# A sequential windowed attention with an expert layer on one core: the order of products, flag and scores within a scan block

## The chip, the cores and the metric

The kernel runs on one core of a Trainium2 chip. The metric is device time in microseconds (us) of one execution, as the median of the runs; lower is better.

## What is computed

The input is `x` of 4 sequences, 2048 steps, 256 features. The first part is a recurrence: each step attends over a window of the last 64 values plus one zero row, and its result enters the window for the next steps.

```python
def step(buf, q_i):
    ki = jnp.concatenate([buf, jnp.zeros((B, 1, D), feature.dtype)], axis=1)
    scores = jnp.einsum('bwd,d->bw', q_i[:, None, :] * ki, w2_w) + w2_b[0]
    alpha = jax.nn.softmax(scores, axis=1)
    v_i = jnp.einsum('bwd,bw->bd', ki, alpha)
    return jnp.concatenate([buf[:, 1:, :], v_i[:, None, :]], axis=1), v_i
_, vs = jax.lax.scan(step, init_buf, qs)
y = jnp.tanh(v_local) * feature + feature
x = _layernorm(x + _layer_norm(y, ln_g, ln_b))
```

The second part routes each row to 2 of 8 experts with a capacity, applies a two-layer network, sums, and normalises again. The change does not touch that part.

## The kernel before

Every value of the recurrence is a mixture of the 64 initial rows of its sequence. So the scan carries coefficients over these rows (64 numbers a step, `Ct`) and scores against them (`sblk`), never values. It works in blocks of 32 steps, `n` from 2 to 63, all 4 sequences side by side on 128 partitions. Within a block the steps depend on each other, and the kernel solves this by sweeps: each sweep takes the rows of the last one (`X`: 32 scores, 64 coefficients and a column of ones) and multiplies them with the exponentials of the scores (`Ein`).

A sweep `k` (six of them, `FIXED`) does this. TensorE makes two products with the same weights: `weigh_b` (97 columns: the rows, and the sum of the exponentials in the last column) and `weigh_a` (132 columns: the scores laid out for the next exponentials, with the sum in one column too; not in the last sweep). To both it has added constants by `const_a` and `const_b` (the part of the rows outside the block, kept in `Apart` or `Asb`). VectorE takes the reciprocal of the sum (`inverse`, L1130) and scales the rows (`scale_rows`, L1134); ScalarE takes the exponential of the scores with that reciprocal as its scale (`weights`, L953). Then the next sweep can begin.

Behind the sweeps comes the check. TensorE turns the coefficients (`turn_coefs`), VectorE compares them with those of the sweep before (`compare`: difference, its maximum L1141, coefficient copy to `Ct`, flag bit L1145), TensorE sums the flag bits (`flag_sum`), VectorE casts the sum to an integer (`flag_out`, L1154), and TensorE, VectorE and ScalarE each load it into a register (`load_flag`: L658, L1158, L959). While it is not zero, a loop makes two more sweeps and checks again.

The next block is prepared beside the sweeps, in slots behind a sweep's constants on TensorE: the window scores (`prep_window`) whose maximum VectorE takes (`prep_max`) and from which POOL makes shifts in three operations (`shifts`: L400, L402, L404, the last writes `Dn`); the shift products (`prep_shift`), the key scores of the older half of the window (`prep_old0`), zero rows (`prep_zero`, which wait for the exponential of the old scores, L942) and the constants (`prep_const`, copied to `Apart` by ScalarE). Behind the check, `old1_scores` makes the key scores of the newer half, which need the new `Ct`, and `first_const` the constants of sweep 0.

The finished rows of earlier blocks pass a second chain beside all this: `values` (TensorE), `tanh` (ScalarE), `ln_y`, `ln_stats`, `norm_y` (VectorE), `inv_std`, `ln_affine`, `ln_residual` (POOL), `norm_x1` (ScalarE), `keep_x1` (POOL), `turn_rows` and `logits` (TensorE), `logits_out` (ScalarE).

The order on each engine is written out by hand in that engine's `scan_block`; engines meet only at semaphores, and an instruction that waits holds up all that follow on its engine. In a few lines, with the sweeps' slots before:

```python
for k in range(1, FIXED):            # TensorE, sweeps
    wait x_done, e_done; weigh_b(k); weigh_a(k); const_a(k + 1); const_b(k + 1)
    # k == 1: prep_window, logits    k == 2: prep_shift    k == 3: prep_old0
    # k == 4: prep_zero              k == 5: prep_const
turn_coefs; turn_rows; old1_scores; flag_sum; first_const; values 0 and 1; load_flag
```

## Time and profile before

| | us |
|---|---|
| median of the runs | 2172.58 |
| lowest and highest | 2172.54, 2178.97 |
| the profiled execution | 2180.42 |
| its span from the first to the last instruction | 2178.6 |
| mean granted TensorE clock in it | 0.884 |

The page of the profile gives TensorE busy for 78% of the span, VectorE 50%, POOL 33% and ScalarE 29%. "Granted clock" is the share of full speed that TensorE was given: 1.00 is 2.4 GHz, 0.50 is 1.2 GHz. Times inside the trace count from the first instruction. The preparation of the scores comes first, then the scan, then routing and the experts.

### The profile page before, as it was taken

The page shows a single profiled execution, that of the slowest core. Times are in us where ns is not written, and L with a number is a line of the kernel's source. Part 1 is how long each engine was busy: PE and PEld are TensorE (multiplying, and loading weights), DVE is VectorE, ACT ScalarE, POOL GpSimd, SP SyncE. Part 2 cuts the span into 40 slices and gives each one's busy share as a digit, 9 for nine tenths or more (in the row PEclk, how much of TensorE's full clock was granted, in tenths as well). Part 3 has the DMA queues.
Part 4 walks back from the last instruction along what each step waited for, and adds up shares of the span by engine and source line. Part 5 has one row for each costly group of instructions (what it writes and reads, how often), then busy time and mean ns, then how long its engine had stood idle before and what let it go on. Part 6 is the DMA issues. An engine that isn't in the chain of part 4 may idle for free.

```text
span 2178.6 us, 39706 instructions
## 1 busy us (share of the span) xinstructions
PE 1699.1 (78%) x12019; PEld 1422.5 (65%) x12019; DVE 1082.9 (50%) x3216; ACT 638.8 (29%) x1503; POOL 722.4 (33%) x1170
## 2 busy tenths in 40 slices
PE   5588888888888888888667999999989999991000
PEld 4477776667767676777545788788878787881000
DVE  2133345554454544444486554445554555444665
ACT  3422233332232323323201433344433443340000
POOL 1112234443343434333303232312231323105786
PEclk9878699999898989899578999999999999996555
DMA  5500000000000000000000121212121221105444
GB/s 132 145 8 1 10 10 10 10 10 10 10 10 10 10 10 10 0 10 10 20 0 27 42 78 49 79 49 78 44 83 46 82 78 46 51 21 159 138 124 129
DMA packets 81658, 100.42 MB, mean 46 GB/s; under 512 B 16985, under 2 KB 71074, under 8 KB 81442
## 3 DMA queue, kind: packets, MB, share of 16 engines
q1 hardware_dynamic: 69282, 65.75, 9.7%
q0 software_dynamic: 12288, 33.57, 5.4%
q8 instruction: 46, 0.75, 0.1%
q14 instruction: 42, 0.34, 0.1%
HBM read 65.74 MB, written 33.56 MB: 46 GB/s over the span
## 4 chain that ended last, share of the span: by engine, by line
PE 64%; issue 13%; DVE 9%; POOL 9%; ACT 3%; DMA 1%; ACTq 0%; POOLq 0%; DVEq 0%; SPq 0%
PE bank L507 62%; POOL wbuf L485 5%; DVE h_low L1372 2%; ACT h_high L1046 1%; DVE stat L1114 1%; ACT Ein L953 1%; POOL Dn L404 1%; DVE Ct L1143 1%; POOL shift_b L402 1%; POOL col L400 1%; DVE w_low L1360 1%; PE bank L841 1%; ACT arena L903 1%; DVE col L1163 1%; DVE col L1130 1%
## 5 line engine op out<-in xcount | busy, mean ns | idle before, releaser
L507 PE MATMUL bank<-w_both,h_high 128*128 128x512 f32 x1024 | 371.6, 404 | 29.6 <-DVE h_low L1372 17.4
L1051 ACT ACTIVATE arena<-bank,b1T 128x512 f32<-128x512 f32 x256 | 176.6, 690 | 553.4 <-PE bank L507 553.0
L1372 DVE TENSOR_TENSOR h_low<-arena,h_high 128x512 fp32r<-128x512 f32 x256 | 203.0, 805 | 234.9 <-ACT h_high L1046 234.8
L460 POOL DMA_INDIRECT stage<-x_rows,slot_token x128 | 139.6, 1090 | 521.4 <-PE bank L841 390.7
L507 PE MATMUL bank<-w_both,h_low 128*128 128x256 f32 x1024 | 290.1, 283 | 0.0
L507 PEld LDWEIGHTS bank<-w_both,h_high 128*128 128x128 f32 x1024 | 195.6, 191 | 79.7 <-DVE h_low L1372 22.6
L953 ACT ACTIVATE Ein<-bank,col 128x128 f32<-128x128 f32 x322 | 118.4, 368 | 427.5 <-PE bank L507 392.7
L507 PE MATMUL bank<-X,Ein 128*128 128x97 f32 (+1 forms) x1140 | 221.5, 316 | 25.0 <-ACT Ein L953 25.0
L1130 DVE RECIPROCAL col<-bank 128x1 f32<-128x1 f32 x384 | 64.8, 169 | 282.8 <-PE bank L507 273.5
L507 PE MATMUL bank<-dT_high,w_high 128*128 128x512 f32 x512 | 200.5, 392 | 5.1 <-POOL w_both L453 3.5
L507 PE MATMUL bank<-dT_high,w_low 128*128 128x512 f32 x512 | 200.6, 392 | 2.7 <-issue 2.7
L507 PE MATMUL bank<-dT_low,w_high 128*128 128x512 f32 x512 | 200.3, 391 | 0.0
L507 PEld LDWEIGHTS bank<-w_both,h_low 128*128 128x128 f32 x1024 | 197.3, 193 | 0.0
L507 PEld LDWEIGHTS bank<-X,Ein 128*128 128x128 f32 x1140 | 172.2, 213 | 36.8 <-ACT Ein L953 32.0
L507 PE MATMUL bank<-R,Eold 128*128 128x132 f32 x744 | 154.3, 322 | 51.9 <-issue 51.9
L371 POOL TENSOR_TENSOR vare<-mv,cst 128x1 f32<-128x1 f32 x128 | 24.3, 190 | 504.4 <-DVE mv L1116 504.4
L485 POOL DMA_INDIRECT wbuf<-expert_out,slot_get x128 | 131.6, 1028 | 117.0 <-DMA expert_out<-orow 78.9
L507 PEld LDWEIGHTS bank<-R,Eold 128*128 128x128 f32 x744 | 119.3, 219 | 74.9 <-issue 69.3
L507 PE MATMUL bank<-Asb,cst 128*128 128x97 f32 (+1 forms) x940 | 159.1, 292 | 2.0 <-issue 2.0
L1046 ACT CAST h_high<-arena 128x512 fp32r<-128x512 f32 x256 | 153.3, 611 | 0.0
L507 PEld LDWEIGHTS bank<-Asb,cst 128*128 128x128 f32 x940 | 145.4, 215 | 3.7 <-issue 3.7
L1382 DVE TENSOR_TENSOR orow<-bank,b_sb 128x256 f32<-128x256 f32 x128 | 54.0, 422 | 148.5 <-PE bank L507 148.5
(174 smaller groups left out, 2925.1 us busy)
## 6 DMA issues: line engine op xcount, KB each, us to landing
wbuf<-in_L_ffn_w SPq DMA_DIRECT2D x16, 1024.0 KB, 8.2
expert_out<-orow SPq DMA_DIRECT2D x32, 512.0 KB, 2.9
stage<-in_L_attn_feature SPq DMA_DIRECT2D x64, 128.0 KB, 2.5
x_rows<-xs SPq DMA_DIRECT2D x16, 512.0 KB
out<-stage SPq DMA_DIRECT2D x64, 128.0 KB, 2.6
xs<-x_rows SPq DMA_DIRECT2D x8, 512.0 KB, 8.2
stage<-x_rows,slot_token POOLq DMA_INDIRECT x128, 2.8
wbuf<-expert_out,slot_get POOLq DMA_INDIRECT x128, 2.9
```

What stands on the lines that cost most here:

```text
L371: pool.tensor_tensor(vare[:, i:i + 1], mv[:, i, 1:2], const("eps"), ALU.add).then_inc(ln_ve[i], 1)
L400: pool.tensor_scalar(mxb, mx, 0.0, w2b_sb[:], ALU.max, ALU.add).then_inc(win_maxb, 1)
L402: pool.tensor_scalar(shift_b[:], mask_b[:], mxb, None, ALU.subtract).then_inc(shift_ready, 1)
L460: pool.indirect_dma_start(stage[j % 2][:, t, :], None, x1d, bass.IndirectOffsetOnAxis(ap=slot_token[:, n:n + 1], axis=0), bounds_check=NT ...
L485: pool.indirect_dma_start(gat[j % NR][:, k, :], None, ffn, bass.IndirectOffsetOnAxis(ap=slot_get[:, k, j:j + 1], axis=0), bounds_check=SLO ...
L507: return pe.matmul(o, l, r, start=start, stop=stop, **kw)
L953: act.activation(Ein[k % 2][:].rearrange("p (b i) -> p b i", b=B), ps_na[k % 2][:, 0:AB].rearrange("p (b i) -> p b i", b=B)[:, :, 0:S], AC ...
L1046: act.copy(h_high[:, m, :], h_raw[:, m, :]).then_inc(h_rounded, 1)
L1051: act.activation(h_raw[:, m, :], ps_h[m % len(ps_h)][:], ACT.Relu, bias=b1T[:, bass.ds(e, 1), m:m + 1].rearrange("p o m -> p (o m)")).then ...
L1130: v.reciprocal(rz, ps_nb[k % 2][:, COL_1:COL_1 + 1]).then_inc(recip_done, 1)
L1372: v.tensor_tensor(h_low[:, m, :], h_raw[:, m, :], h_high[:, m, :].bitcast(F32), ALU.subtract).then_inc(h_ready, 1)
L1382: v.tensor_tensor(orow[s % 2][:, t, :], ps_o[t % 2][:, D:2 * D], b2_sb[:, bass.ds(u * 2 + p, 1), :].rearrange("p o d -> p (o d)"), ALU.add ...
```

## The change

It reorders work within a scan block, and moves three operations.

- In a sweep `weigh_a` is issued ahead of `weigh_b`, and the reciprocal reads the sum in the score product (except in the sweeps that make none); ScalarE no longer waits for that product itself.
- `prep_window` and `prep_max` come first in a block. `prep_shift`, `prep_old0` and `prep_zero` each move one sweep ahead; `prep_const` is split between sweeps 4 and 5; `logits` go from sweep 1 to sweep 4.
- Behind the check `first_const` and `flag_sum` come ahead of `old1_scores`; the flag bit ahead of the coefficient copy, the cast ahead of the row copy.
- `values` are made one block later, half in sweep 5 and half behind `old1_scores`, and no longer in each pass of the loop; `tanh`, `ln_y`, `ln_stats`, `norm_y`, `ln_affine` and `ln_residual` follow with changed places.
- The copy of the old scores' rows goes from VectorE to ScalarE. The flag's sum and the newer key scores get other places in PSUM.

```diff
-        ps_flag = ps_z[0:1, W + E:W + E + 1]
+        ps_flag = ps_na1[0:1, 200:201]
-        ps_old1n = ps_misc[:, 416:416 + S]
+        ps_old1n = ps_z[:, 0:S]
...
@@ gpsimd @@
             def scan_block(n, p):
-                if row(n, 2):
-                    inv_std(0, n - 2)
                 if scanned(n + 1):
                     shifts(n)
                 if row(n, 3):
+                    ln_affine(n - 3)
+                    ln_residual(n - 3, row(n, 4))
                     inv_std(1, n - 3)
                 if scanned(n + 2):
                     fetch_s0(n + 2, p)
                 if row(n, 2):
-                    ln_affine(n - 2)
+                    inv_std(0, n - 2)
                 if row(n, 3):
                     keep_x1(n - 3)
-                if row(n, 2):
-                    ln_residual(n - 2, row(n, 3))
...
@@ tensor @@
             def sweeps(n, p, prep):
...
+                if prep:
+                    prep_window(n, 1 - p)
                 pe.wait_ge(r1_ready, c)
                 pe.wait_ge(e1_ready, c)
+                weigh_a(0, Eold[1][:], R[slot])
                 weigh_b(0, Eold[1][:], R[slot])
-                weigh_a(0, Eold[1][:], R[slot])
...
-                    weigh_b(k, Ein[(k + 1) % 2][:], X[(k + 1) % 2])
                     if k < FULL:
                         weigh_a(k, Ein[(k + 1) % 2][:], X[(k + 1) % 2])
+                    weigh_b(k, Ein[(k + 1) % 2][:], X[(k + 1) % 2])
...
-                    if k == 1:
+                    if k == 1 and prep:
+                        prep_shift(n)
+                    if k == 2 and prep:
+                        prep_old0(n, 1 - p, 1 - p)
+                    if k == 3 and prep:
+                        prep_zero(n)
+                    if k == 4:
                         if prep:
-                            prep_window(n, 1 - p)
+                            prep_const_a(n, 1 - p)
                         if row(n, 4):
                             logits(n - 4)
-                    if k == 2 and prep:
-                        prep_shift(n)
-                    if k == 3 and prep:
-                        prep_old0(n, 1 - p, 1 - p)
-                    if k == 4 and prep:
-                        prep_zero(n)
-                    if k == 5 and prep:
-                        prep_const(n, 1 - p)
+                    if k == 5:
+                        if prep:
+                            prep_const_b(1 - p)
+                        hold(pe, "pe", th_done, n - 1)
+                        values(n - 1, 1 - p, 0)
 
             def next_start(n, p, prep, c):
 
+                if prep:
+                    pe.wait_ge(apart_ready, n)
+                    first_const()
+                flag_sum(c)
                 if prep:
                     old1_scores(n, 1 - p, c + 1)
                 else:
                     hold(pe, "pe", ct_ready, c + 1)
-                flag_sum(c)
-                if prep:
-                    first_const()
-                hold(pe, "pe", th_done, n)
-                values(n, p, 0)
-                values(n, p, 1)
...
                 next_start(n, p, prep, c)
+                values(n - 1, 1 - p, 1)
                 pe.reg_mov(left, PAIRS)
                 load_flag(c)
...
@@ scalar @@
-            def prep_old0(nb):
+            def prep_old0(nb, slot):
                 act.wait_ge(old0_all, nb)
                 act.activation(Eold[0][:], ps_old, ACT.Exp).then_inc(e0_ready, 1)
+                hold(act, "act", old0_psum, nb)
+                act.copy(R[slot][:, W:GX], ps_old0n).then_inc(r0_ready, 1)
...
                 for k in range(FULL):
                     act.wait_ge(recip_done, t0 + k + 2)
-                    act.wait_ge(a_psum, te + k + 1)
                     weights(k)
...
                     if k == 1:
-                        tanh(n - 1, checks(act, n, extra))
-                    if k == 2:
-                        if prep:
-                            prep_zero(n, 1 - p)
+                        tanh(n - 2)
+                    if k == 2 and prep:
+                        prep_zero(n, 1 - p)
+                    if k == 3 and prep:
+                        prep_old0(n, 1 - p)
+                    if k == 4:
                         if row(n, 4):
                             logits_out(n - 4)
-                    if k == 3 and prep:
-                        prep_old0(n)
-                    if k == 4 and row(n, 3):
-                        norm_x1(n - 3)
+                        if row(n, 3):
+                            norm_x1(n - 3)
...
@@ vector @@
             def inverse(k, t):
-                v.reciprocal(rz, ps_nb[k % 2][:, COL_1:COL_1 + 1]).then_inc(recip_done, 1)
+                z_sum = ps_na[k % 2][:, S:S + 1] if k != 5 and k != 7 else ps_nb[k % 2][:, COL_1:COL_1 + 1]
+                v.reciprocal(rz, z_sum).then_inc(recip_done, 1)
...
                 v.tensor_reduce(dmax, dif[:], AX.X, ALU.max, apply_absolute_value=True).then_inc(dmax_got, 1)
+                v.wait_ge(dmax_got, c)
+                v.tensor_scalar(dgt, dmax, TOL, None, ALU.is_gt).then_inc(dmax_ready, 1)
                 v.wait_ge(ct_psum, c)
                 v.tensor_copy(Ct[0:W, p, :], ps_ct).then_inc(ct_ready, 1)
-                v.wait_ge(dmax_got, c)
-                v.tensor_scalar(dgt, dmax, TOL, None, ALU.is_gt).then_inc(dmax_ready, 1)
...
+                if prep:
+                    prep_max(n)
                 for k in range(FIXED):
-                    v.wait_ge(b_psum, t0 + k + 1)
-                    inverse(k, t0 + k)
+                    if k < FULL:
+                        v.wait_ge(a_psum, te + k + 1)
+                        inverse(k, t0 + k)
+                        v.wait_ge(b_psum, t0 + k + 1)
+                    else:
+                        v.wait_ge(b_psum, t0 + k + 1)
+                        inverse(k, t0 + k)
                     scale_rows(k, X[k % 2] if k < FULL else R[p]).then_inc(x_done, 1)
                     if k == 0:
...
-                        if row(n, 2):
-                            ln_stats(n - 2, 0, y)
+                        if row(n, 3):
+                            norm_y(n - 3)
                     if k == 1 and prep:
-                        prep_max(n)
+                        prep_shift(n, 1 - p)
                     if k == 2:
-                        if prep:
-                            prep_shift(n, 1 - p)
-                        if row(n, 3):
-                            ln_stats(n - 3, 1, z)
-                    if k == 3 and row(n, 2):
-                        norm_y(n - 2)
+                        ln_y(n - 2)
+                    if k == 3 and row(n, 3):
+                        ln_stats(n - 3, 1, z)
                     if k == 4:
-                        if prep:
-                            prep_old0(n, 1 - p)
-                        ln_y(n - 1)
+                        ln_stats(n - 2, 0, y)
                 c = checks(v, n, extra)
                 compare(c, p)
+                flag_out(c)
                 if prep:
                     old1_rows(p, c + 1)
-                flag_out(c)
```

## Rows read from the trace of the kernel before

**Rows 1.** Busy time by stretches: from:to, length, busy and count by engine, clock, DMA.

```profile
core 0: us, PE busy (x) PEld busy (x) DVE busy (x) ACT busy (x) POOL busy (x), PEclk, DMA share, GB/s
483.38:510.61 27.23, 22.64 (x233) 19.03 (x232) 13.92 (x59) 8.65 (x29) 10.99 (x26) 1.00 0.00 0
523.99:572.25 48.26, 42.58 (x347) 36.43 (x347) 20.71 (x88) 13.07 (x43) 16.50 (x39) 0.79 0.00 0
536.00:537.00 1.00, 0.08 (x1) 0.11 (x1) 0.00 (x0) 0.00 (x0) 0.00 (x0) 0.50 0.00 0
112.47:1060.40 947.93, 807.45 (x7370) 682.39 (x7369) 440.93 (x1853) 272.59 (x877) 337.92 (x797) 0.90 0.02 8
1060.40:1088.00 27.60, 9.38 (x45) 6.17 (x46) 12.49 (x29) 6.01 (x15) 9.95 (x23) 0.52 0.06 20
```

**Rows 2.** Timeline of a block's sweeps: start, duration, engine, line, operation, count, idle before.

```profile
509.70 0.69 PE L507 MATMUL bank<-R,Eold 128*128 128x97 f32 x4 [1.14 <-issue]
...
511.10 0.64 PE L507 MATMUL bank<-X,Ein 128*128 128x97 f32 x4
...
512.09 0.32 PE L507 MATMUL bank<-Ct,sblk 64*32 64x64 f32 x8
...
512.80 0.69 PE L507 MATMUL bank<-X,Ein 128*128 128x97 f32 x4
...
513.56 0.37 ACT L953 ACTIVATE Ein<-bank,col 128x128 f32<-128x128 f32 x1 [1.08 <-PE bank L507]
...
514.47 0.38 PE L507 MATMUL bank<-cst,shift_b 128*4 128x128 f32 x2 [0.55 <-POOL Dn L404]
...
514.83 0.72 PE L507 MATMUL bank<-X,Ein 128*128 128x97 f32 x4
...
516.70 0.27 ACT L942 ACTIVATE Eold<-bank 128x128 f32<-128x128 f32 x1
516.86 0.52 PEld L507 LDWEIGHTS bank<-X,Ein 128*128 128x128 f32 x4 [0.55 <-ACT Ein L953]
...
517.70 0.49 PE L507 MATMUL bank<-zrow,zexp 4*128 4x132 f32 x2
...
518.44 0.36 PE L507 MATMUL bank<-X,Ein 128*128 128x97 f32 x2
```

**Rows 3.** The same timeline behind that block's last sweep, to the next block.

```profile
518.64 0.42 PE L507 MATMUL bank<-R,Eold 128*128 128x132 f32 x2
...
518.98 0.46 PE L507 MATMUL bank<-zrow,zexp 4*128 4x97 f32 x2
...
519.37 0.46 PE L507 MATMUL bank<-R,Eold 128*128 128x97 f32 x2
...
519.59 0.22 DVE L1141 TENSOR_REDUCE col<-dif 128x1 f32<-128x64 f32 x1
...
520.55 0.66 PE L507 MATMUL bank<-sblk,Ct 68*128 68x128 f32 x10 [0.39 <-DVE Ct L1143]
...
521.02 0.20 PE L507 MATMUL bank<-cst,col 128*1 128x1 f32 x2
...
521.15 0.69 PE L507 MATMUL bank<-Apart,cst 128*128 128x132 f32 x4
...
521.38 0.14 DVE L1154 CAST flag<-bank 1x1 int32<-1x1 f32 x1
...
521.76 0.64 PE L507 MATMUL bank<-init,Ct 64*32 64x128 f32 x16
...
523.08 0.69 PE L507 MATMUL bank<-R,Eold 128*128 128x97 f32 x4 [0.67 <-issue]
```

**Rows 4.** Loads of the flag, whole run, then a block: count, ns, first and last start.

```profile
L658 PEldq TENSOR_LOAD <-flag x68: 298/302/486, 125.3 to 1061.5; - x68
...
L658 PEldq TENSOR_LOAD <-flag x1: 303/303/303, 508.2 to 508.2; - x1
...
L1158 DVEq TENSOR_LOAD <-flag x1: 301/301/301, 507.8 to 507.8; - x1
```

**Rows 5.** The y product over the whole run: lowest, median and highest ns.

```profile
L1109 DVE SCALAR_TENSOR_TENSOR y<-th,xs x64: 414/812/815, 99.6 to 1064.7; 128x256 f32<-128x256 f32 x64
```

More of the change, by code:

```diff
@@ L647, in prep_zero, with prep_const_a @@
                 mm(a[:, :, 0:S], ident, const("mask_in").rearrange("p (b i) -> p b i", b=B), start=False, stop=False)
-            def prep_const(nb, slot):
+            def prep_const_a(nb, slot):
                 pe.wait_ge(r0_ready, nb)
@@ L653, in prep_const, with prep_const_b @@
                 mm(ps_a[:, AB:ALEN], zexp[W:AUG, :], zrow[W:AUG, :], stop=False)
+            def prep_const_b(slot):
                 mm(ps_a[:, AB:ALEN], Eold[0][:], R[slot][:], start=False).then_inc(const_psum, 1)
@@ L758, in scan_block @@
                     pe.wait_ge(e_done, te1 + 2)
+                    weigh_a(0, Ein[1][:], R[p])
                     weigh_b(0, Ein[1][:], R[p])
-                    weigh_a(0, Ein[1][:], R[p])
                     const_b(1, Asb)
@@ L784, in _ @@
             prep_zero(1)
-            prep_const(1, 0)
+            prep_const_a(1, 0)
+            prep_const_b(0)
             old1_scores(1, 0, 1)
             first_const()
-            pe.wait_ge(th_done, 1)
-            values(1, 1, 0)
-            values(1, 1, 1)
             for n in range(2, 4):
@@ L799, in _ @@
             for n in range(NT, NT + 4):
+                if row(n, 1):
+                    hold(pe, "pe", th_done, n - 1)
+                    values(n - 1, 1, 0)
+                    values(n - 1, 1, 1)
                 if row(n, 4):
@@ L992, in scan_block @@
                     act.wait_ge(recip_done, act.snap(extra) + (n - 1) * FIXED + 2)
-                    act.wait_ge(a_psum, act.snap(extra) + (n - 1) * FULL + 2)
                     weights(6)
@@ L1017, in _ @@
                     rows_out(n - 4)
-                if row(n, 1):
-                    tanh(n - 1, checks(act, n, extra))
+                if row(n, 2):
+                    tanh(n - 2)
                 if row(n, 4):
@@ L1208, in scan_block @@
                     t1 = v.snap(extra) + (n - 1) * FIXED
+                    if prep:
+                        v.wait_ge(r1_ready, checks(v, n, extra) + 1)
                     scale_rows(5, R[p]).then_inc(x_again, 1)
-                    v.wait_ge(a_psum, v.snap(extra) + (n - 1) * FULL + 1)
-                    v.wait_ge(e_done, v.snap(extra) + (n - 1) * FULL + 2)
+                    v.wait_ge(a_psum, v.snap(extra) + (n - 1) * FULL + 2)
+                    inverse(6, t1)
                     v.wait_ge(b_psum, t1 + 1)
-                    inverse(6, t1)
                     scale_rows(6, X[0]).then_inc(x_done, 1)
@@ L1242, in _ @@
             for n in range(NT, NT + 3):
+                if row(n, 3):
+                    norm_y(n - 3)
                 if row(n, 2):
-                    ln_stats(n - 2, 0, y)
+                    ln_y(n - 2)
                 if row(n, 3):
@@ L1247, in _ @@
                 if row(n, 2):
-                    norm_y(n - 2)
-                if row(n, 1):
-                    ln_y(n - 1)
+                    ln_stats(n - 2, 0, y)
             done = [0]
```

15 lines of the change are left out of this document (4 added, 11 removed).

## The prediction, made from these rows

> **What bounds the kernel now.** I read the busy time by stretches first. The scan takes 947.9 of the 2178.6 us of the profiled execution, and behind it 27.6 us of draining rows [rows 1]. Blocks come in pairs of 27.23 us at the granted clock of 1.00 (2.4 GHz), so 13.61 us each, 62 of them in the code. All counted engines leave idle time in it, so the scan is bound by a chain. 68 loads of the flag by TensorE [rows 4] mean 62 blocks and 6 extra passes of the loop.
>
> Then I read one block in order of time, as starts of TensorE's groups. The six sweeps start at 509.70, 511.10, 512.80, 514.83, 516.86 and 518.44 [rows 2]: slots of 1.40, 1.70, 2.03, 2.03 and 1.58 us, in sum 8.74. What a sweep needs by itself: the Ein activation starts 0.76 after the sweep (512.80 to 513.56), lasts 0.37, and the next sweep can start 0.05 later, so 1.18 us [rows 2]. All slots but the first are longer because of what stands in them: in sweep 1 the window scores and the logits (from 512.09 to 512.80, 0.71), in sweep 2 the wait for POOL's Dn (the row of 514.47 names it, idle 0.55), in sweep 3 a VectorE that is late with the reciprocal, in sweep 4 the zero rows (517.70 to 518.44, 0.74) [rows 2].
>
> Behind the last sweep lie 4.64 us, from 518.44 to the next block's 523.08. The flag is cast until 521.52, 3.08 behind the sweep's start; 1.56 more pass until TensorE multiplies again, 0.67 of them idle for "issue", which is the load of the flag, its branch and register work [rows 3]. At the end of an odd block the loop's branch comes on top. This tail is a third of the block, and the sum below gets nearly all its gain there.
>
> **The change part by part.** Durations are of rows, in us of one block.
>
> *Product order.* ScalarE's exponentials need the score product and the reciprocal of its sum; both now come from the product issued first. The reciprocal waited for the 97-column product, now for the 132-column one, so little moves: the activation's start stays about 0.76 behind the sweep. It loses one wait of its own, which no row here prices alone; I bound the effect by 0 and -0.1 per sweep and take 0.
>
> *Slots.* Sweep 0 stays 1.40. Sweep 1: its products and constants hold TensorE 0.99 (511.10 to 512.09), then the shift group 0.36 (514.47 to 514.83): 1.35 instead of 1.70 [rows 2]. The shift chain, from window scores to the shift group, takes 2.38 (512.09 to 514.47). The scores now start the block, some 0.24 to 0.3 ahead of sweep 0, and the slot for the shift opens 0.3 + 1.40 + 0.99 = 2.69 later: the wait is covered, by 0.3. Without that cover each tenth that POOL or VectorE is late costs a tenth. Sweep 2: 0.99, then the key scores of the old block, 0.47 to 0.60 (520.55 to 521.02, or to 521.15): 1.46 to 1.59, I take 1.50, instead of 2.03 [rows 2, 3]. Sweep 3 gets a **new wait**: the zero rows now stand there, and they need the exponential of the old weights, which ScalarE issues behind this very sweep's Ein. That exponential ends at 516.97, 0.11 behind the start of the sweep that its Ein released [rows 2]. So 1.18 + 0.11, some 0.1 until TensorE wakes, and the zero rows' 0.74: 2.13, against 2.03. Queued behind that wait on TensorE stands sweep 4, the next on the chain. Sweep 4: 0.84 for products and one constant (516.86 to 517.70), then 0.34 and 0.39 of the constants of the old block (518.64 to 518.98 to 519.37), in sum 1.57, and the logits [rows 2, 3]. Window scores (now ahead of sweep 0, with nothing beside them) and logits keep their 0.71 wherever they stand [rows 2]. Sum: 1.40 + 1.35 + 1.50 + 2.13 + 1.57 + 0.71 = 8.66 instead of 8.74. **The sweeps gain 0.08**; bounds by the key scores, the 0.1 per sweep and the wake-up: -0.2 to +0.4.
>
> *Tail.* The old block's last constant product stood 0.93 behind the sweep's start (518.44 to 519.37); it now stands 0.20 behind it (as 518.64) because the rest moved ahead, so the copy that the first constants need can be sooner by up to 0.73, less what ScalarE has yet to do there (logits copy and normalised row, now in front of it). The flag bit follows the reduction (ends 519.81, 1.37 behind the sweep) by its own 0.14, no longer by the coefficient copy: 1.55 [rows 3]. In front of the flag's sum stand now the first constants, 0.4 to 0.61 (521.15 to 521.76), no longer the key scores, which had waited for the coefficients until 520.55 [rows 3]. So the sum starts 1.95 to 2.55 behind the sweep, against 2.58 (521.02). The cast ended 0.50 after that; with the row copy no longer in front of it I take 0.40 to 0.50. The cast ends at 2.35 to 3.05 instead of 3.08: a gain of 0.03 to 0.73; I take 0.7, nearest to the early end, since nothing that remains in front needs the key scores. Then the load: TensorE's stands at 508.2, VectorE's at 507.8 for the same cast [rows 4], because the value products (0.64 from 521.76) are in TensorE's queue ahead of it [rows 3]. Half of them go to sweep 5 under the scaling of the last rows, half stay. I take 0.3 of the 0.4, bounds 0 and 0.4. **The tail gains 1.0**, bounds 0 to 1.1. Key scores, ScalarE's exponential and the row copy now run under the load; they take less than the 1.56 behind the cast [rows 3]. VectorE's own load now waits for the row copy; it was ready 0.4 before TensorE's.
>
> *VectorE and ScalarE.* The statistics (sweep 2) no longer stand ahead of a reciprocal that waits; they go to sweeps 3 and 4, whose slots of 2.13 and about 2 cover them. In sweep 2 the y product enters. It takes 0.41 to 0.81 [rows 5]. From the scaling (done before Ein, 1.13 behind the sweep) to the next reciprocal (some 0.4 into the next sweep) there are 1.50 + 0.4 - 1.13 = 0.77: barely covered, price 0.04.
> By the Trainium skill, page "SBUF — State Buffer", section "SBUF: two separate sides", a VectorE operation with two SBUF inputs and a GpSimd operation exclude each other for the whole instruction; the trace agrees as far as the same product takes 0.41 and 0.81 [rows 5]. By that rule y could wait for a whole POOL operation and cost more than 0.04 here; the sum would lose an estimated 0.3 a block.
>
> *Sum.* 0.08 + 1.0 = 1.08 a block, times 62 = 67 us. The 6 extra passes have the same tail: 6. The rows now take their three steps one after the other instead of side by side while the scan drains (27.6 [rows 1]); I take +5, bounds 0 and +10. In sum -68.
>
> *Clock.* The clock fell while TensorE waited for the flag: 0.50 (1.2 GHz) in 536 to 537, with TensorE busy 0.08 of 1 us [rows 1]. The three blocks around one such fall take 48.26 us at a mean of 0.79, against 40.84 for three at 1.00: 7.4 a fall [rows 1]. Over the scan the mean is 0.90. The falls come at long intervals because the pairs repeat almost alike; with shorter blocks that pattern goes, and I can't place the new falls. Work gets denser, the wait for the flag stays: I take two falls more, +15, bounds -30 (four falls fewer than now) and +45 (six more).
>
> So 2180.4 (the profiled execution) - 68 + 15 = 2127.4. The median of the runs, 2172.6, lies 7.8 below the profiled execution, so **2120 us**.
>
> **The rivals.**
> *More comes through* (0.15): sweeps at their best bound, no more falls. 62 x 1.5 = 93 and 7 more, so about 2075. For it: each gain in the sweeps is bounded by rows with idle time in them.
> *Little comes through* (0.15): the load of the flag still queues behind key scores and values on TensorE, VectorE is late in sweep 3 and the shift chain just misses its slot: 0.3 to 0.5 a block, 19 to 31 us, so 2145 to 2160 with the clock's share. For it: three covers of 0.3 or less.
> *Nothing is gained* (0.05): the new wait in sweep 3 and the window scores, bare at the block's start, take all that the tail gives: about 2172.
> *Slower, by the clock* (0.10): its place is the flag's wait. With the pairs no longer alike, it falls every few blocks. Price 7.4 a fall; from 9 falls more the 68 are spent, with 14 it is 2180.4 - 68 + 104 - 7.8, some 2208.
> By the Trainium skill, page "TensorE: Matmul & The Clock Gate", section "What's actually happening", the slow clock is the default and activity releases it; the fall in 536 to 537 agrees [rows 1]. That rule alone would make a wait that stays as long a danger for every block.
> Against it: the stretch behind the last sweep gets more work per us than before, not less.
>
> **How the numbers follow.** My forecast (2095 to 2145 by its bounds) has 0.55. Faster by over 0.3% (6.5 us, about what a measurement of this kernel can tell from no change): 0.55 + 0.15 + 0.15 = 0.85. Same 0.05, slower 0.10. The range leaves out the slower case and the outer parts of both neighbours: 2070 to 2160.
>
> **What would show it.** Right: blocks of about 12.5 us at clock 1.00; the flag's cast 0.7 sooner behind the last sweep and ahead of the key scores' row copy; TensorE's load at VectorE's or sooner; the wait for Dn gone, and a new idle of TensorE in sweep 3 that ends with ScalarE's old weights. Wrong: slots 1 and 2 as long as before, released by POOL or VectorE; a cast that ends no sooner; a mean clock in the scan under 0.8.

## The result, and the profile after

The changed kernel takes 2160.8 us (median; 2150.4 to 2163.7) beside 2176.2 us for the kernel before on the same chip: ratio 0.9927, 95% interval 0.9902 to 0.9953. It is faster by 15.4 us (0.7%), not by the 53 that were forecast, and 0.8 us outside the range. The profiled execution took 2162.2 us against 2180.4. Ratios leave out executions more than 1.5% longer than the fastest of their kernel, which matters most for the kernel before with a padded sweep 3: 5 of its 10, the profiled one among them.

First the busy time by stretches of the changed kernel, with the columns of [rows 1]: the scan, the scan behind the early blocks (from block 8 on), one block without any low clock (block 13), two neighbouring microseconds of another block's flag wait, and the 1.5 us around a load of the flag.

```profile
core 0: us, PE busy (x) PEld busy (x) DVE busy (x) ACT busy (x) POOL busy (x), PEclk, DMA share, GB/s
110.20:1033.67 923.47, 827.74 (x7221) 701.96 (x7220) 413.76 (x1771) 268.08 (x930) 336.16 (x783) 0.87 0.03 9
237.09:1033.67 796.58, 719.82 (x6319) 611.79 (x6318) 361.30 (x1540) 237.28 (x827) 306.32 (x713) 0.87 0.03 9
311.49:324.32 12.83, 11.37 (x118) 9.49 (x117) 6.88 (x29) 4.32 (x17) 5.52 (x13) 1.00 0.00 0
293.50:294.50 1.00, 0.14 (x8) 0.00 (x0) 0.05 (x1) 0.00 (x0) 0.00 (x0) 1.00 0.00 0
294.50:295.50 1.00, 0.78 (x10) 0.64 (x11) 0.23 (x1) 0.00 (x0) 0.00 (x0) 0.58 0.00 0
394.00:395.50 1.50, 0.93 (x18) 0.50 (x18) 0.34 (x2) 0.28 (x1) 0.00 (x0) 1.00 0.80 280
```

And the same stretch from block 8 on in the kernel before:

```profile
260.78:1050.12 789.34, 672.16 (x6327) 568.38 (x6327) 381.59 (x1597) 238.58 (x770) 302.07 (x714) 0.93 0.03 9
```

A block at full clock became shorter, as forecast: 12.83 us where an odd block of before takes 13.85 (the pair's 27.23 of [rows 1] less the even block's 13.38 of [rows 2, 3]). But the 55 blocks from block 8 on take 796.6 us, 7 more than the 789.3 of before. The granted clock explains it: its mean there fell from 0.93 to 0.87. With two levels, 1.00 and 0.50, that is 26% of the stretch at the low one instead of 14%. In the clock's records the falls in this stretch (changes from 1.00 to 0.50) are 47 instead of 10. The whole net gain lies ahead of block 8, where each block makes a second pass: 21 us less (148.3 to 126.9 us), again with less low clock (70 to 35 us).

The timeline of block 13, the one without low clock, from its first sweep to the next block's. It answers to [rows 2, 3]:

```profile
310.51 0.66 PE L505 MATMUL bank<-R,Eold 128*128 128x132 f32 x4
...
311.90 0.61 PE L505 MATMUL bank<-X,Ein 128*128 128x132 f32 x4
...
312.89 0.38 PE L505 MATMUL bank<-cst,shift_b 128*4 128x128 f32 x2
...
313.26 0.69 PE L505 MATMUL bank<-X,Ein 128*128 128x132 f32 x4
...
314.30 0.82 DVE L1113 SCALAR_TENSOR_TENSOR y<-th,xs 128x256 f32<-128x256 f32 x1
...
314.78 0.69 PE L505 MATMUL bank<-X,Ein 128*128 128x132 f32 x4
...
315.31 0.17 DVE L1135 RECIPROCAL col<-bank 128x1 f32<-128x1 f32 x1 [0.19 <-PE bank L505]
...
315.77 0.27 ACT L948 ACTIVATE Eold<-bank 128x128 f32<-128x128 f32 x1
...
316.14 0.46 PE L505 MATMUL bank<-zrow,zexp 4*128 4x132 f32 x2 [0.23 <-issue]
...
316.86 0.59 PE L505 MATMUL bank<-X,Ein 128*128 128x132 f32 x4
...
318.70 0.44 PE L505 MATMUL bank<-X,Ein 128*128 128x97 f32 x2
...
320.18 0.15 DVE L1148 TENSOR_SCALAR col<-col 128x1 f32<-128x1 f32 x1
...
320.76 0.19 PE L505 MATMUL bank<-cst,col 128*1 128x1 f32 x2
...
320.99 0.15 DVE L1159 CAST flag<-bank 1x1 int32<-1x1 f32 x1 [0.46 <-PE bank L505]
...
321.50 0.42 PE L505 MATMUL bank<-init,Ct 64*32 64x128 f32 x8
321.64 0.19 DVE L1154 COPY R<-bank 128x32 f32<-128x32 f32 x1 [0.50 <-PE bank L505]
...
323.00 0.32 PE L505 MATMUL bank<-Ct,sblk 64*32 64x64 f32 x8 [1.08 <-issue]
...
323.33 0.66 PE L505 MATMUL bank<-R,Eold 128*128 128x132 f32 x4
```

The slots of sweeps 0 to 4 are 1.39, 1.36, 1.52, 2.08 and 1.84 us. Dn no longer shows as a wait in front of the shift group (312.89). In sweep 3 the zero rows start 0.10 behind the end of ScalarE's old weights (315.77 + 0.27 to 316.14). The cast ends at 321.14, 2.44 behind the last sweep's start, where [rows 3] had 3.08.

The last row but one is the place of the falls: all 47 start 1.0 to 2.5 us behind the start of a load of the flag by TensorE. TensorE idles 1.08 us in the flag's wait, and in the microsecond from 293.50 on (the same wait in another block) it is busy for 0.14; the clock is still 1.00 there and falls in the next. The timeline of that place: the four products that take 0.66 in block 13 (323.33) take 1.18.

```profile
294.72 0.44 PE L505 MATMUL bank<-Ct,sblk 64*32 64x64 f32 x8 [1.08 <-issue]
295.09 1.18 PE L505 MATMUL bank<-R,Eold 128*128 128x132 f32 x4
```

The loads of the flag in the changed kernel, as [rows 4]: TensorE's over the whole run, TensorE's and VectorE's in block 13, and TensorE's in the block whose 1.5 us stand above. Columns: count, lowest, median and highest ns, first and last start.

```profile
L658 PEldq TENSOR_LOAD <-flag x68: 298/302/1032, 121.7 to 1043.4; - x68
L658 PEldq TENSOR_LOAD <-flag x1: 302/302/302, 321.6 to 321.6; - x1
L1163 DVEq TENSOR_LOAD <-flag x1: 305/305/305, 321.8 to 321.8; - x1
L658 PEldq TENSOR_LOAD <-flag x1: 905/905/905, 394.6 to 394.6; - x1
```

There are 68 again, so the same 6 extra passes. TensorE's load now stands 0.2 ahead of VectorE's instead of 0.4 behind it. New is the highest value: every fourth block the load takes 0.9 us instead of 0.30. In that block the row store is under way (280 GB/s from 394.00 to 395.50); it is issued every four blocks:

```profile
393.37 0.36 SPq L323 DMA_DIRECT2D x_rows<-xs  x1
```

In the kernel before, the store is issued at 410.75 and the load stands at 413.1 and takes 303 ns: the transfer is ending. The change brought the load into it, in 15 blocks, at 0.6 us each (TensorE's idle time there is 1.29 instead of 0.68).

### The profile page after: what moved, and what is told of

The parts are those of the page before. It is cut to its first block, busy times and chain, and to the rows that moved or that the text cites. A ratio compares the mean times of both kernels' runs of the same rounds, so it can differ in the third digit from the quotient of the medians.

```text
span 2160.4 us, 39750 instructions
## 1 busy us (share of the span) xinstructions
PE 1724.0 (80%) x11923; PEld 1446.8 (67%) x11923; DVE 1060.5 (49%) x3154; ACT 637.6 (30%) x1565; POOL 728.1 (34%) x1170
## 4 chain that ended last, share of the span: by engine, by line
PE 73%; issue 11%; POOL 7%; DVE 5%; ACT 2%; DMA 1%; ACTq 0%; POOLq 0%; SPq 0%; DVEq 0%
PE bank L505 71%; POOL wbuf L483 5%; DVE h_low L1374 1%; ACT h_high L1050 1%; PE bank L574 1%; PE bank L676 1%; DVE w_low L1362 1%; PE bank L847 1%; ACT arena L909 1%; POOL rstd_out L496 0%; DVE dT_high L1352 0%; DVE dT_low L1355 0%; DMA bqcol<-in_L_attn_wq_b 0%; DVE dT L1285 0%; POOL w_both L451 0%
## 5 line engine op out<-in xcount | busy, mean ns | idle before, releaser
L505 PE MATMUL bank<-X,Ein 128*128 128x132 f32 (+1 forms) x1140 | 222.0, 318 | 2.2 <-DVE X L1139 2.0
L505 PEld LDWEIGHTS bank<-X,Ein 128*128 128x128 f32 x1140 | 182.9, 223 | 10.6 <-ACT Ein L961 3.2
L505 PE MATMUL bank<-R,Eold 128*128 128x132 f32 x744 | 170.9, 354 | 1.6 <-issue 1.4
L505 PE MATMUL bank<-Asb,cst 128*128 128x97 f32 (+1 forms) x940 | 168.3, 302 | 3.2 <-issue 3.2
L505 PEld LDWEIGHTS bank<-R,Eold 128*128 128x128 f32 x744 | 141.1, 255 | 10.9 <-issue 5.9
L1139 DVE TENSOR_SCALAR X<-bank,col 128x96 f32<-128x96 f32 x316 | 100.3, 317 | 47.3 <-PE bank L505 24.2
```

Source lines behind the costliest of these rows:

```text
L505: return pe.matmul(o, l, r, start=start, stop=stop, **kw)
L1139: return v.tensor_scalar(dst[:, 0:GX], ps_nb[k % 2][:, 0:GX], rz, None, ALU.mult)
```

## The experiments

The runs come from several chips. On each of them the kernel before was run too, with medians from 2169.7 to 2180.1 us, and every ratio is against the kernel before on the same chip.

**Is it the clock, and where?** Theory: the low clock of the flag's wait ate the gain. Rival: new waits did. The idle product is TensorE work that nobody reads; every result of the kernel stays.

```diff
+            def filler(times):
+                for _ in range(times):
+                    mm(ps_ln[:, 256:512], ident, cst[:, 0:256])
...
                 values(n - 1, 1 - p, 1)
+                if prep:
+                    filler(2)
                 pe.reg_mov(left, PAIRS)
                 load_flag(c)
```

Two products in the changed kernel:

> The changed kernel with two idle products of TensorE (a constant by a constant, 256 columns, into columns that nobody reads) queued ahead of the flag's load in every block but the last. Theory clock: blocks that see no fall take about 12.6 us (12.83 and 12.58 stand in the changed kernel's trace), and the fall of the granted clock behind nearly every flag wait makes them 14.5; work in that wait keeps the clock at 1.00, so some 55 blocks lose 1.9 us each and the time falls by about 105 us, to some 2055. Theory waits: the new wait in sweep 3 and the window scores at the block's start took the gain; the idle products change nothing or cost some 0.4 us a block, 2160 to 2185, at whatever clock.

Measured: 2073.9 us, ratio 0.951 (0.946 to 0.957). The same in the kernel before:

> The kernel before with the same two idle products ahead of the flag's load. Theory clock: it loses only the four late falls of its trace (7.4 us each) and part of the low clock of the first blocks, so 2125 to 2145, and the change is then worth 62 times about 1.05 us between these two kernels, some 65 to 80 us. Theory waits: no gain against the kernel before beyond its few falls, and no more than 15 us between this kernel and the changed one with the same products.

Measured: 2147.5 us, ratio 0.988 (0.981 to 0.996). One product in the changed kernel:

> The changed kernel with one idle product in place of two. Theory clock: half of the work in the wait keeps the clock up in part of the blocks, between 2055 and 2160. Theory waits: as with none, 2160 to 2175.

Measured: 2063.8 us, ratio 0.946 (0.941 to 0.952). One product in the kernel before:

> The kernel before with one idle product of TensorE (128 x 128 by 256 columns, into columns nobody reads) in front of its load of the flag. Theory (the product takes away the falls of the clock, and nothing else): the before kernel has few falls late in the scan, so it gains about as much as with two idle products, 0.98 to 0.995 of the kernel before, 2140 to 2160 us, and one product does as well as two. Rival (the second product was needed): more low clock than with two, 2155 to 2170.

Measured: 2140.7 us, ratio 0.986 (0.981 to 0.991). And two products in the new wait of sweep 3 instead (`if k == 3: filler(2)` ahead of `prep_zero`):

> The changed kernel with the two idle products in sweep 3, where TensorE waits for the exponential of the old scores, and none in the flag's wait. Theory clock, with the flag's wait as the place where the clock is lost: the falls stay, 2155 to 2185. If work anywhere in the block kept the clock up, the time would fall to some 2060 to 2090 as with the products in the flag's wait.

Measured: 2167.5 us, ratio 0.994 (0.991 to 0.997). The changed kernel with one idle product, from block 8 on, and its timeline between two blocks:

```profile
239.45:945.72 706.27, 665.18 (x6431) 543.04 (x6431) 379.32 (x1541) 237.78 (x826) 303.15 (x712) 0.99 0.03 10
```

```profile
403.53 0.42 PE L505 MATMUL bank<-init,Ct 64*32 64x128 f32 x8
403.67 0.19 DVE L1160 COPY R<-bank 128x32 f32<-128x32 f32 x1 [0.50 <-PE bank L505]
...
403.88 0.30 PEld L505 LDWEIGHTS bank<-cst 128*128 128x128 f32 x2 [0.20 <-issue]
403.88 0.70 PE L505 MATMUL bank<-cst 128*128 128x256 f32 x2
404.56 0.18 PEld L505 LDWEIGHTS bank<-Ct,sblk 64*32 64x32 f32 x8 [0.39 <-issue]
404.59 0.32 PE L505 MATMUL bank<-Ct,sblk 64*32 64x64 f32 x8
```

The clock's mean is 0.99, the falls 2, and 97 us are gone. The load is issued at 403.6, the product runs from 403.88 to 404.58, beside load and branch; the idle time of 1.08 has become 0.20 and 0.39. The same work in sweep 3, from block 8 on:

```profile
241.44:1040.90 799.46, 735.87 (x6539) 612.26 (x6538) 370.88 (x1540) 237.83 (x827) 306.25 (x713) 0.92 0.03 9
```

There 25 falls stay, all behind the load, and blocks without any low clock take 13.44 us, some 0.7 more than with the product in the flag's wait. So work elsewhere does take away half of the falls, but it stands on the chain and costs what it saves. The gain is lost to the clock, and in the flag's wait. With two products in both kernels, on one chip, the change is worth 2147.5 - 2073.9 = 74 us. With one product, on two chips, it is 77 us between the medians and 86 by the ratios.

**Which part gives the gain at full clock?** The prediction put 1.0 us a block on the tail and 0.08 on the sweeps. Both halves with one idle product; first the tail's order alone in the kernel before (the flag's sum gets its new place in PSUM too):

```diff
+                    first_const()
+                flag_sum(c)
+                if prep:
                     old1_scores(n, 1 - p, c + 1)
...
+                v.tensor_scalar(dgt, dmax, TOL, None, ALU.is_gt).then_inc(dmax_ready, 1)
                 v.wait_ge(ct_psum, c)
                 v.tensor_copy(Ct[0:W, p, :], ps_ct).then_inc(ct_ready, 1)
...
+                flag_out(c)
                 if prep:
                     old1_rows(p, c + 1)
```

> The kernel before with the new tail alone (first constants and the flag's sum ahead of the old block's key scores on TensorE, the flag bit ahead of the coefficient copy and the flag's cast ahead of the row copy on VectorE), the sweeps as before, and one idle product ahead of TensorE's load. Theory (the prediction's split: the tail gives 1.0 us a block, the sweeps 0.08): 68 us below the kernel before with the same idle product, about 2075 to 2085, clean blocks of 12.6 us. Bounded by the values still in front of TensorE's load (0.3 of the 1.0): then 45 to 50 us, about 2100. Rival (the tail has nothing to give as long as VectorE's load or the key scores end the block): within 20 us of the kernel before with the idle product.

Measured: 2120.3 us, ratio 0.977 (0.972 to 0.981). Then the changed kernel with those three places put back:

> The changed kernel with its tail put back (key scores of the old block ahead of the flag's sum and the first constants, coefficient copy ahead of the flag bit, row copy ahead of the flag's cast), the sweeps as changed, and one idle product ahead of TensorE's load. Theory (the split): the sweeps gain 0.08 and half of the values gone from the tail up to 0.3 a block, so 5 to 25 us below the kernel before with the idle product, about 2125 to 2145. Rival (the sweeps carry the gain): 50 us or more below it, under 2100.

Measured: 2120.0 us, ratio 0.975 (0.971 to 0.979). The two, and the kernel before with one idle product, from block 8 on:

```profile
252.21:1003.94 751.73, 679.58 (x6440) 556.98 (x6439) 392.38 (x1597) 238.26 (x771) 303.04 (x714) 0.98 0.03 10
```

```profile
253.69:1007.09 753.40, 711.14 (x6431) 572.36 (x6431) 370.46 (x1541) 237.80 (x826) 306.09 (x713) 0.93 0.03 10
```

```profile
257.93:1021.20 763.27, 672.75 (x6440) 554.24 (x6439) 382.56 (x1597) 237.59 (x771) 302.27 (x714) 0.98 0.03 10
```

Blocks without low clock (clean blocks), on average, counted in the trace from one copy of Asb to the next: 13.63 us in the kernel before with the product, 13.47 with the tail, 12.91 with the sweeps, 12.75 with both. So the tail's order gives 0.16, the rest 0.72, and they add up to the 0.88 of both. Both expectations missed the share. In the tail alone the first constants still wait for the old block's last constant product, and the cast comes 0.25 sooner behind the last sweep. In the other kernel, with the old order, it comes 0.23 sooner, and 0.89 sooner behind the copy of Asb, as the sweeps between the two are shorter; TensorE's load, with half of the values gone from in front of it, follows the cast by 0.19 instead of 0.52. That kernel's times hide its gain: its clock is at 0.93, the others' at 0.98. The idle product is not enough there: 16 falls are left, and 13 of them start up to 1.3 us ahead of the load, in the tail, and not in the flag's wait.

**The product order alone.** The changed kernel with one idle product, the 97-column product first again, and the waits that go with it:

> The changed kernel with one idle product ahead of TensorE's load and the product order undone: the 97-column product first, the reciprocal from it, ScalarE waiting for the score product by itself. The prediction took 0 for the order, with bounds 0 and 0.1 a sweep. Theory (the chain of a sweep goes through the scaling of the rows, which needs the 97-column product and the reciprocal in either order): within 8 us of the changed kernel with one idle product, 2056 to 2072. Rival (the order is worth 0.1 a sweep): 0.5 a block, 31 us more, about 2095.

Measured: 2078.1 us, ratio 0.956 (0.951 to 0.961), 14 us above the run with the new order (22 by the ratios, as they are of two chips), between what theory and rival expected. Clean blocks take 12.81 instead of 12.75 us, 4 us in all, and there are 5 falls instead of 2, with 49 us at the low clock instead of 12. The order is worth 0.01 a sweep at full clock, not 0.1.

**Do the values hold the clock?** The change took half of the value products out of the tail. Both halves back, without the idle product:

```diff
-                        values(n - 1, 1 - p, 0)
...
+                hold(pe, "pe", th_done, n - 1)
+                values(n - 1, 1 - p, 0)
                 values(n - 1, 1 - p, 1)
```

> The changed kernel with one part undone and no idle product: both halves of the value products stand behind the key scores in the tail again, ahead of TensorE's load, and none of them in sweep 5. Theory (the clock falls because the change took TensorE's work away from the flag's wait): half of the values is about as long as the idle product, so the falls go and the time is near that of the changed kernel with one idle product, 2060 to 2085. Rival (the falls come from the shorter block, wherever the work stands): the falls stay, 2150 to 2175. Rival (the load behind more products is the next wait): no falls, but 0.3 a block later, 2085 to 2100.

Measured: 2180.8 us, ratio 1.002 (0.999 to 1.005). And both halves in sweep 5:

> The changed kernel with both halves of the value products in sweep 5 and none ahead of TensorE's load. Theory (work in the flag's wait keeps the clock): still less work in the wait, so falls behind every block, at least as long as in the changed kernel; 2165 to 2210. Rival (the falls come from the shorter block): as many falls as in the changed kernel, the load 0 to 0.3 a block sooner, 2140 to 2160.

Measured: 2125.2 us, ratio 0.978 (0.971 to 0.986). My theory fell: more of the kernel's own work ahead of the load gives 51 falls, less gives 36. The timeline of the first, in a block without row store, suggests why:

```profile
445.80 0.64 PE L505 MATMUL bank<-init,Ct 64*32 64x128 f32 x16
...
447.46 0.32 PE L505 MATMUL bank<-Ct,sblk 64*32 64x64 f32 x8 [1.01 <-issue]
```

The 16 short products delay the load (issued at 446.1) and leave the idle time behind it nearly as long as it was (1.01 for 1.08), while the idle product is one long product that runs behind the load's issue. No run separates that from the kind of product.

**Is it the length of a block?** TensorE idles in the flag's wait about as long before as after (1.14 and 0.67 us in odd and even blocks against 1.08 and 0.68, and 1.29 beside a row store), but with 10 falls against 47. Theory P: blocks of 13.6 us meet the falls rarely. Theory D: more idle time, more falls. Padding by a VectorE reduction that nobody reads:

```diff
                         v.wait_ge(a_psum, te + k + 1)
+                        if k in (1, 3):
+                            v.tensor_reduce(pad[:, 0:1], cst[:, 0:D], AX.X, ALU.max)
                         inverse(k, t0 + k)
```

> The changed kernel with two idle reductions of VectorE (128 x 256 into a column that nobody reads, some 0.42 us each), ahead of the reciprocals of sweeps 1 and 3: each block gets about 0.85 us longer, with TensorE idle there, and the flag's wait stays as it is. Clean blocks come to 13.5 to 13.65 us, the length that they have in the kernel before. Theory P (how often the clock falls hangs on the length of a block, as the flag's wait comes round at it): few falls as in the kernel before, fewer than 20 behind the early blocks, against 47; the padding is given back, 2120 to 2165 us. Theory D (TensorE's idle share decides): more idle time, so at least as many falls, 2200 us or more.

Measured: 2214.1 us, ratio 1.015 (1.008 to 1.022); 47 falls, longer ones, and the clock at 0.81:

```profile
243.35:1087.37 844.02, 762.24 (x6320) 639.38 (x6319) 399.48 (x1650) 239.59 (x828) 309.71 (x713) 0.81 0.02 9
```

> The changed kernel with one such reduction, in sweep 1: blocks 0.42 us longer, 13.1 to 13.2 when clean. Theory P: neither the length of before nor that of the changed kernel, falls behind every few blocks, 25 to 50 of them, 2150 to 2190 us. Theory D: as many falls as in the changed kernel or more, and 28 us for the padding, 2185 to 2200.

Measured: 2158.1 us, ratio 0.992 (0.989 to 0.994).

> The kernel before with one such reduction in sweep 1: blocks 0.42 us longer, 14.05 when clean. Theory P (the few falls of the kernel before hang on its block length): falls behind every few blocks, 2230 us or more. Theory D: about as few falls as before, 2200 to 2210, the padding alone.

Measured: 2176.3 us, ratio 0.998 (0.994 to 1.002). These two tell nothing of P: the padding of sweep 1 (0.42 us) was hidden, clean blocks stay at 12.9 us (there is one) and 13.6. In the changed kernel the reciprocal of sweep 1 comes 0.33 later and that of sweep 2 only 0.06. So the last two pad sweeps 3 and 4 (0.5 us each, `k in (3, 4)`), and sweep 3 of the kernel before:

> The changed kernel with an idle reduction of VectorE (128 x 348, some 0.5 us) ahead of the reciprocals of sweeps 3 and 4, where the padding of sweep 3 did lengthen the block (by 0.39 us): clean pairs of blocks come to 27.0 to 27.4 us, as in the kernel before (27.23), with TensorE idle as long in the flag's wait as in the changed kernel. Theory P (the number of falls hangs on the length of a pair): under 20 falls behind the early blocks, 2120 to 2165 us. Theory D (idle time of TensorE in a block decides): 40 falls or more, 2220 us or more.

Measured: 2235.5 us, ratio 1.024 (1.015 to 1.033); 52 falls.

> The kernel before with one idle reduction of VectorE (128 x 256, 0.42 us) ahead of the reciprocal of sweep 3, where VectorE is late already: clean pairs of about 28.0 us instead of 27.23. Theory P: the falls come every few blocks, 30 or more, 2240 us or more. Theory D: about 10 falls as in the kernel before or a few more, and the padding of 26 us, 2195 to 2215.

Measured: ratio 1.003 (0.998 to 1.008). The profiled execution took 2217.9 us beside 2178.7 for the fastest of this kernel, so its count of falls is not firm. Its clean pairs take 27.81 us, and it has 12 falls; P expected 30 or more and is not borne out.

In the changed kernel, paddings that lengthened the block made the low clock grow (209 us in the stretch from block 8 on, 329 with sweeps 1 and 3, 395 with 3 and 4), as D has it, but not in the flag's wait. There the falls went from 47 to 25 and 23; the other 22 and 29 start some 4 us ahead of the next load, behind an idle time of 0.56 and 0.65 us in sweep 3 that was 0.23 without the padding. So these paddings made the block longer and made a new place for falls at once, and can't tell P from D; and their clean blocks took 13.2 us, so pairs of 27.2 were not reached. The run with two products in sweep 3 made the block longer (13.44) without new idle time: 25 falls for 47, as P has it, but it also adds work. Nor does the length of the wait decide alone: with both value halves in sweep 5 it is 1.18 instead of 1.08, with 36 falls for 47.

The falls come in a pattern. In the kernel before, those behind a load start at 535.8, 651.8, 795.2, 911.2 and 1027.3 us, 8 or 10 blocks apart (and one at 276.4); the other four start 17 us behind one of them, in the next block's tail. In the changed kernel two blocks of every eight (20 and 21, 28 and 29, 36 and 37, 44 and 45) see only 1.0 to 1.6 us of low clock, the others mostly 4 to 5. With the same wait in every block, it seems to count when the wait comes, not only how long it is; no run isolates this. **Why the same wait costs the clock so rarely before stays open.**

**A version that beats both.** The new wait of sweep 3 exists because the old block's key scores share a bank with the sum of the constants. With a bank of their own, and one idle product:

```diff
+        ps_old0 = ps_ln[:, 256:256 + P]
...
-                pe.wait_ge(e0_ready, nb)
...
+                        hold(pe, "pe", th_done, n - 1)
```

> The changed kernel with one idle product ahead of TensorE's load, and the old weights' key scores of sweep 2 in a PSUM bank of their own, so that the zero rows no longer wait for ScalarE's exponential of them in sweep 3 (the new wait of the prediction). Theory (that wait is on the chain): sweep 3 takes 0.99 for products and constants and 0.74 for the zero rows, 1.73 instead of 2.08, so 0.35 a block, 22 us below the 2064 of the changed kernel with one idle product: about 2042. Rival (the wait covers something that is late anyway, VectorE's reciprocal or the old weights in sweep 4): within 8 us of 2064. Rival (the granted clock falls more often again, now that the stretch is denser): over 2070.

Measured: 2052.5 us, ratio 0.944 (0.938 to 0.949): 11 us below 2063.8, with clean blocks of 12.52 instead of 12.75 us. By the ratios, which are of two chips, it is 5 us. The blocks gain 0.23 where 0.35 was expected, and 6 falls instead of 2 take some of it back: neither theory alone. The same bank with both value halves in the tail and no idle product:

> As the run with both halves of the value products in the tail, and the old weights' key scores of sweep 2 in a bank of their own, so that the zero rows don't wait for ScalarE. Theory: 0.2 a block below that run, as between the two runs with the idle product (clean blocks 12.52 against 12.75 on average), so 2045 to 2065. Rival (a denser sweep 3 makes the falls come back): above that run.

Measured: 2154.2 us, ratio 0.990 (0.986 to 0.994), 27 below the run without the bank, but far from the 2045 to 2065 that were expected: that number took the falls as gone, and 48 are left. And bank, one idle product and both value halves in sweep 5:

> The changed kernel with one idle product ahead of TensorE's load, the key scores of sweep 2 in a bank of their own, and both halves of the value products in sweep 5: TensorE's load has the idle product alone in front of it behind the key scores. From the runs: 2052 with one half in the tail; TensorE's load comes up to 0.3 sooner, but VectorE's, behind the row copy, is the later one by 0.3 already, so 0 to 0.1 a block, 2045 to 2052. Rival (the product now ends before the load does, and the falls come back): over 2060.

Measured: **2030.6 us, ratio 0.931** (0.925 to 0.937), more than was expected. From block 8 on, and its tail:

```profile
231.82:907.17 675.35, 648.22 (x6432) 544.15 (x6431) 380.93 (x1540) 237.29 (x827) 302.88 (x713) 1.00 0.03 11
```

```profile
390.01 0.70 PE L506 MATMUL bank<-cst 128*128 128x256 f32 x2
390.14 0.19 DVE L1161 COPY R<-bank 128x32 f32<-128x32 f32 x1 [0.50 <-PE bank L506]
390.79 0.18 PEld L506 LDWEIGHTS bank<-Ct,sblk 64*32 64x32 f32 x8 [0.49 <-issue]
```

One fall is left, and clean blocks take 12.22 us. What comes last now is VectorE's load, behind the row copy (390.14).

## Why the prediction missed

**What bounds the kernel** held: a chain, with the flag's wait at its end.

**Slots** held in size. Forecast 1.40, 1.35, 1.50, 2.13 and 1.57 plus 0.71 for window scores and logits, in sum 8.66; measured 8.19 with the logits, and 0.33 for the window scores, in sum 8.52, a gain of 0.22 where 0.08 was taken (bounds -0.2 to 0.4). The new wait of sweep 3 is there, at its forecast price (2.08 for 2.13). The shift chain is covered, by some 0.3 as I had it. The y product of this block took its 0.82 beside GpSimd (over the run its median is 0.42), and the reciprocal behind it still waited 0.19 for TensorE (315.31). By the Trainium skill, page "SBUF — State Buffer", section "SBUF: two separate sides", such a product can wait for a whole GpSimd operation. The trace agrees: the GpSimd operation under way had 0.53 us left (to 314.83) when the product started, and the product took 0.41 longer than its 0.41. The 0.3 a block that I estimated from that rule did not come.

**Tail.** The cast is 0.64 sooner (forecast 0.7) and TensorE's load stands ahead of VectorE's, as forecast. The late bound of 2.55 for the flag's sum has no rows behind it (1.55 and 0.61 make 2.16); it started at 2.06. Behind the cast TensorE multiplies again after 1.86 (321.14 to 323.00), where an odd block of before took 2.02, from the end of this cast to the 509.70 of [rows 2]:

```profile
507.54 0.14 DVE L1154 CAST flag<-bank 1x1 int32<-1x1 f32 x1
```

That is 0.16 where 0.3 was taken, so the tail gives 0.80 and not 1.0. What I missed is the row store: the load now meets it in every fourth block and takes 0.9 us, 0.15 a block on average. I had followed the moved steps on the engines, but not the DMA that leaves at a fixed place in every fourth block. The credit for the tail's gain was wrong too: its own order is worth 0.16. Of the other 0.72 the slots give 0.22, so most comes from the constants and values that left the tail.

**Sum.** 0.22 and 0.80 make the 1.02 of block 13, against 1.08; on average it is 0.88 (12.75 against 13.63, both with the idle product). With the early blocks' second pass, the change is worth 74 to 86 us with the idle products in both kernels, where I had 68. The drain didn't lengthen: from the last block's copy of Asb to the end 1126.7 us (2160.4 - 1033.67) against 1128.5.

**Clock: the step that failed.** "I take two falls more, +15, bounds -30 and +45." From block 8 on, 55 blocks at 13.61 us [rows 1] would take 749; before they took 789, so 40 were lost to the low clock. At 12.75 they would take 701, and they took 797: 95 lost. So +55 instead of +15, beyond the upper bound. Over the whole scan the idle products say the same: two or one of them bring 4.1 to 4.7% in the changed kernel and 1.2 to 1.4% in the kernel before, a difference of 65 to 71 us. The count was wrong, 37 falls more and not two, and the price too. The stretch of 48.26 us that gave the 7.4 holds two falls of the clock's records (535.8 and 552.8), so 3.7 each; the ten of before cost 4.0 each, and the 47 cost 2.0. I had priced a rare, long low clock and counted it rarely; what came was a short one behind nearly every wait. The rival "slower by the clock" named the place and the pattern ("it falls every few blocks"), with 0.10; at its price the 47 would have been a slowdown by far. "Work gets denser" was no argument for fewer falls: the wait stayed. By the Trainium skill, page "TensorE: Matmul & The Clock Gate", section "A second HAM failure mode: psum-queue depth-cycling", frequent short idle spells of TensorE between groups of products make the clock go to and fro; the 47 falls agree, at idle spells of 0.68 to 1.29 us.

The measured 15 us come out of these terms: 55 blocks x 0.87 = 48 gained, 55 lost to the clock, 21 gained in the early blocks, and 4 at the ends, in sum 18 between the profiled executions (2180.4 to 2162.2).

## What to carry to other kernels

Where a loop stops TensorE for a branch in every round, read the granted clock round by round before pricing anything else: a gain on the chain can be paid back in full at the low clock. In this kernel one long product issued just ahead of the load runs beside load and branch and costs the chain next to nothing (clean blocks of 13.63 us in the kernel before with it, 13.61 [rows 1] without); sixteen short products there delayed the load instead. It helped as far as the falls lay in that wait: with the old tail's order 16 falls stayed, most of them elsewhere. A step that is brought forward can run into a transfer that leaves at a fixed time: look for each DMA issued in the block, also those of every fourth one.

## What the runs showed that I had not expected

- A load of the flag takes 0.30 us alone and 0.9 beside a row store at some 280 GB/s. By the Trainium skill, page "DMA: Bandwidth & Descriptors", section "Latency and other measured facts", such a load has a floor of about 600 ns; here it is 298 to 302 ns when nothing else moves, and the measurement decides.
- One idle product of 0.70 us a block brings 97 us; two bring 87.
- Value products in the wait (64 x 32 weights, 16 of them in 0.64 us) don't hold the clock, and without them there are fewer falls than with them (36, 47 and 51 for none, half and all).
- A 0.42 us reduction on VectorE in sweep 1 costs nothing in either kernel.
